# Shared weights rounded early, x tiles loaded early, and the final sums gathered into freed weight memory

**Profiler page.** How to read it: one execution, slowest core, us unless ns; L and a number is a source line. 1 busy time by engine, 2 the same in 40 slices (tenths; PEclk the granted TensorE clock), 3 DMA queues, 4 the chain that set the end, 5 groups by cost and what they waited for, 6 DMA issues and landing times.

```text
span 2239.7 us, 32858 instructions; the slowest of 8 cores (2217.3 to 2239.7 us)
## 1 busy us (share of the span) xinstructions
PE 2002.5 (89%) x13695; PEld 834.3 (37%) x13792; DVE 616.3 (28%) x660; ACT 1353.6 (60%) x1587; POOL 286.7 (13%) x523
## 2 busy tenths in 40 slices
PE   5999999999999898998989898999987399989984
PEld 2444444444422222222222222222222266556531
DVE  4444345343520111112021111102021122222255
ACT  3555555554389898998989999999920022112110
POOL 2000000000011222212130111001010011101022
PEclk9999999999999899999999999999999699999999
DMA  9866666655392672729354351500055975644588
GB/s 149 188 149 159 150 141 163 144 138 137 112 169 57 140 124 73 145 53 186 74 132 114 98 148 54 158 16 1 1 201 174 207 235 175 205 175 161 173 277 282
DMA packets 144932, 315.80 MB, mean 141 GB/s; under 512 B 64144, under 2 KB 96912, under 8 KB 133264
## 3 DMA queue, kind: packets, MB, share of 16 engines
q0 software_dynamic: 23040, 123.79, 29.0%
q1 hardware_dynamic: 121744, 189.90, 26.5%
HBM read 310.96 MB, written 136.31 MB: 200 GB/s over the span
## 4 chain that ended last, share of the span: by engine, by line
PE 47%; ACT 25%; issue 14%; DMA 11%; DVE 2%; ACTq 0%; SPq 0%; POOL 0%; PEldq 0%; DVEq 0%; PEld 0%; POOLq 0%
ACT qw L1056 22%; PE psK L668 9%; PE psV L680 6%; PE psS L769 4%; PE psGx L877 4%; PE psUx L877 4%; PE psD L905 3%; DMA y<-xr 3%; PE psO L789 2%; PE psK L748 2%; ACT x L967 2%; DMA r_spill<-xr 2%; DMA qw<-wgu_d,widx 2%; PE psGx L917 2%; PE psUx L917 2%
## 5 line engine op out<-in xcount | busy, mean ns | idle before, releaser
L1056 ACT ACTIVATE qw<-psS 128x1024 bf16<-128x1024 f32 (+1 forms) x1056 | 964.6, 1149 | 49.2 <-PE psS L769 48.1
L769 PE MATMUL psS<-qw,kring 64*128 64x512 bf16 (+15 forms) x2560 | 417.5, 350 | 80.2 <-ACT qw L1056 78.4
L789 PE MATMUL psO<-qw,vring 128*64 128x512 bf16 (+15 forms) x2560 | 339.8, 355 | 19.6 <-DVE cw L1324 11.5
L1066 ACT ACTIVATE sg<-psGx 128x512 bf16<-128x512 f32 x78 | 46.6, 597 | 405.6 <-PE psUx L877 303.7
L769 PEld LDWEIGHTS psS<-qw,kring 64*128 64x128 bf16 x2560 | 106.3, 93 | 437.5 <-ACT qw L1056 391.6
L802 PE MATMUL psL<-qw,ones_blk 128*32 128x512 bf16 (+12 forms) x2560 | 231.8, 352 | 1.8
L668 PE MATMUL psK<-xnp,wk_sb 128*128 128x512 bf16 x978 | 223.6, 379 | 4.4 <-ACT kev L987 1.8
L680 PE MATMUL psV<-wv_sb,xnp 128*128 128x512 bf16 x1000 | 224.3, 379 | 2.2
L527 POOL TENSOR_TENSOR qw<-qw,msk_sb 128x128 bf16<-128x128 bf16 (+1 forms) x288 | 114.4, 400 | 825.6 <-ACT qw L1056 823.6
L1318 DVE COPY l_sb<-psL 128x512 f32<-128x512 f32 (+1 forms) x32 | 22.1, 690 | 689.8 <-PEq L834 689.8
L987 ACT CAST kev<-psK 128x512 bf16<-128x512 f32 x128 | 74.7, 585 | 138.2 <-PE psK L668 133.2
(11 more groups left out here) (195 smaller groups left out, 1615.1 us busy)
## 6 DMA issues: line engine op xcount, KB each, us to landing
ys<-ysb SPq DMA_DIRECT2D x46, 512.0 KB, 4.7
qw<-x_o POOLq DMA_DIRECT2D x16, 1024.0 KB, 9.6
k_spill<-kev SPq DMA_DIRECT2D x32, 512.0 KB, 4.2
v_spill<-vev SPq DMA_DIRECT2D x32, 512.0 KB, 6.5
kring<-k_spill SPq DMA_DIRECT2D x8, 2048.0 KB, 11.0
vring<-v_spill SPq DMA_DIRECT2D x8, 2048.0 KB, 27.9
wgu_d<-wexp POOLq DMA_DIRECT2D x16, 1024.0 KB, 23.2
xch<-x_b POOLq DMA_DIRECT2D x15, 1024.0 KB, 10.9
```

Of the source, the lines that this page charges most:

```text
L769: ins = t.matmul(psS[n % 2][:, h * 512 + c0: h * 512 + c0 + 512 - q0], kring[rb][h * 64:h * 64 + 64, kt * 128:kt * 128 + 128], q_sb[h * 64 ...
L789: t.matmul(psO[q % 2][h * 64:h * 64 + 64, q0:512], vring[rb][:, kt * 128 + h * 64: kt * 128 + h * 64 + 64], pt[n % 5][:, h * 512 + c0: h * ...
L1056: a.activation(bass.AP(qw, 8 * T + (n % 5) * 1024, [[QW, 128], [512, 2], [1, wide]]), bass.AP(psS[n % 2], 0, [[1024, 128], [512, 2], [1, w ...
```

**Timings so far.**

| what | value |
|---|---|
| median of 3 runs | 2240.16 us (2233.94 to 2246.05) |
| the profiled execution | 2241.6 us, span 2239.7 us on its slowest core |
| spans of the 8 cores | 2217.3 to 2239.7 us |
| PE busy | 2002.5 us (89%) |
| ACT busy | 1353.6 us (60%) |
| DVE busy | 616.3 us (28%) |
| DMA moved | 315.80 MB, mean 141 GB/s |

**Reference program.**

```python
xn = layernorm(x)
# attention: 16 heads of 64, causal
q, k, v = xn @ Wq, xn @ Wk, xn @ Wv
ctx = softmax(mask(q @ k.T / 8)) @ v
attn = ctx @ Wo + bo
# experts: 8 of width 512, best 2 per token by sigmoid score
out = sum over e of where(token chose e, mlp_e(xn) * wmean[e], 0)
# shared expert of width 1024
out = out + silu(xn @ sg.T) * (xn @ su.T) @ sd.T
y = x + attn + out
```

**Patch.** The three shared weights are rounded to bf16 into a new DRAM tensor `wsh_d` by GpSimd's queue in groups 16 to 21 of attention; they are then loaded from there by SyncE's queue, one each at blocks 0, 1 and 2, where before GpSimd's queue loaded and rounded all three after the output projection, ahead of the weights of block 2. The bias `bo` and the first seven x tiles are loaded while the last pair of heads runs (their memory now lies where the first of the two key and value buffers was). For the last stage, 13 of the 16 tiles from `r_spill` go into memory of the expert weights and inputs that is used up, each with its own place, and the three last tiles of the first half stay in their buffers and are not stored; the gathers have four pairs of buffers in place of two. In the second half of that stage VectorE adds the shared expert's result first, and the gathered results one tile later.

```diff
         for i in range(2):
             kring.append(sb(m, f"kring{i}", [128, PFX], BF16))
             vring.append(sb(m, f"vring{i}", [128, PFX], BF16))
+        l_sb = sb(m, "l_sb", [128, 512], F32)
+        rl_sb = sb(m, "rl_sb", [128, 512], F32)
+        xf = [sb(m, f"xf{i}", [128, D], F32) for i in range(2)]
...
@@ -238,13 +240,24 @@
         suw = cw[:, 8 * 2 * IE:16 * 2 * IE]
         sdw = cw[:, 16 * 2 * IE:16 * 2 * IE + 8 * D]
         xr = [sb(m, f"xr{i}", [128, D], F32) for i in range(3)]
+        gat = [sb(m, f"gat{i}", [128, D], F32) for i in range(4)]
+        bo_sb = sb(m, "bo_sb", [1, D], BF16)
...
+
+        free = [wgu[1][:, i * 2048:(i + 1) * 2048] for i in range(4)]
+        free += [wdn[1][:, i * 2048:(i + 1) * 2048] for i in range(2)]
+        free += [wgu[0][:, i * 2048:(i + 1) * 2048] for i in range(4)]
+        free += [xsT[1][:, :], xsT[0][:, :], wdn[0][:, 0:2048]]
+        home = [0, 1, 2, 3, 8, 9, 10, 11, 12, 13, 4, 14, 15]
+        res = {tt: mem.bitcast(F32) for tt, mem in zip(home, free)}
+        for tt in (5, 6, 7):
+            res[tt] = xr[tt % 3][:, :]
+        pairs = [(gat[0], gat[1]), (gat[2], gat[3]), (ysb[0], ysb[1]), (ysb[2], ysb[3])]
         xr = xr + gat
...
+        def round_shared(k):
+            src = (sgwT, suwT, sdwT)[k // 2]
+            at = k % 2 * 64 * 8 * D
+            g.dma_start(out=bass.AP(wsh_d, (k // 2) * 128 * 8 * D + at,
+                                    [[8 * D, 64], [2048, 4], [1, 2048]]),
+                        in_=bass.AP(src, at, [[8 * D, 64], [2048, 4], [1, 2048]])
+                        ).then_inc(s_wsh, 16)
+
...
-
+            elif q < 2 * NE + 6:
+                round_shared(q - 2 * NE)
+            if q == NGRP - 3:
+
+                g.wait_ge(s_pav, 7 * NUH)
+                g.dma_start(out=bo_sb[:, :], in_=bo[:, :]).then_inc(s_bo, 16)
 
         g.wait_ge(s_pav, 8 * NUH)
-        g.wait_ge(s_ctx, NGRP)
-        g.dma_start(out=bo_sb[:, :], in_=bo[:, :]).then_inc(s_bo, 16)
 
...
             load_down(b)
-
-        g.wait_ge(s_o, 2 * NQT)
-        for dst, src in ((sgw, sgwT), (suw, suwT), (sdw, sdwT)):
-            g.dma_start(out=dst, in_=src[:, :]).then_inc(s_shw, 16)
-
         load_gate_up(2)
...
             g.wait_ge(s_xst3[i], 16 * len(range(i, NQT, 7)))
         for tt in range(NQT):
-            if tt >= 2:
-                g.wait_ge(s_c1, tt - 1)
-                g.wait_ge(s_c2, tt - 1)
+            if tt >= 4:
+                g.wait_ge(s_c1, tt - 3)
+                g.wait_ge(s_c2, tt - 3)
             for k, idx in enumerate((idx1, idx2)):
                 g.indirect_dma_start(
-                    out=gat[2 * (tt % 2) + k][:, :], out_offset=None, in_=ys[:, :],
+                    out=pairs[tt % 4][k][:, :], out_offset=None, in_=ys[:, :],
                     in_offset=bass.IndirectOffsetOnAxis(ap=idx[:, tt:tt + 1], axis=0)
-                    ).then_inc(s_gat[tt % 2], 16)
+                    ).then_inc(s_gat[tt % 4], 16)
...
         def choices(tt):
-            k = NQT + HT + tt
-            v.wait_ge(s_gat[tt % 2], 32 * (tt // 2 + 1))
-            v.wait_ge(s_xl[slot(k)], 16 * used(k))
-            v.scalar_tensor_tensor(xr[slot(k)][:, :], gat[2 * (tt % 2)][:, :], coef1[:, tt:tt + 1],
-                                   xr[slot(k)][:, :], ALU.mult, ALU.add).then_inc(s_c1, 1)
+            first, second = pairs[tt % 4]
+            v.wait_ge(s_gat[tt % 4], 32 * (tt // 4 + 1))
+            if tt < HT and tt in home:
+                v.wait_ge(s_res[tt], 16)
+            v.scalar_tensor_tensor(res[tt], first[:, :], coef1[:, tt:tt + 1],
+                                   res[tt], ALU.mult, ALU.add).then_inc(s_c1, 1)
             v.wait_ge(s_c1, tt + 1)
-            v.scalar_tensor_tensor(xr[slot(k)][:, :], gat[2 * (tt % 2) + 1][:, :],
-                                   coef2[:, tt:tt + 1],
-                                   xr[slot(k)][:, :], ALU.mult, ALU.add).then_inc(s_c2, 1)
+            v.scalar_tensor_tensor(res[tt], second[:, :], coef2[:, tt:tt + 1],
+                                   res[tt], ALU.mult, ALU.add).then_inc(s_c2, 1)
+
+        def shared_last(tt):
+            v.wait_ge(s_res[tt], 16)
+            for hc in range(2):
+                v.wait_ge(s_d, 2 * d_at[("s", tt // 4, tt % 4)] + hc + 1)
+                half = res[tt][:, hc * 512:hc * 512 + 512]
+                v.tensor_tensor(half, psD[hc][:, :], half, ALU.add).then_inc(s_shd, 1)
 
         v.wait_ge(s_coef, 4)
+        v.wait_ge(s_shd, 2 * HT)
         tail = [(tb, ic) for tb in range(NCHO // 2, NCHO) for ic in range(8)]
         for n, (tb, ic) in enumerate(tail):
             shared_hidden(tb, ic)
             if n % 2 == 1 and n // 2 < HT:
                 choices(n // 2)
         for tt in range(HT, NQT):
-            choices(tt)
-            v.wait_ge(s_c2, tt + 1)
-            k = NQT + HT + tt
-            for hc in range(2):
-                v.wait_ge(s_d, 2 * d_at[("s", tt // 4, tt % 4)] + hc + 1)
-                half = xr[slot(k)][:, hc * 512:hc * 512 + 512]
-                v.tensor_tensor(half, psD[hc][:, :], half, ALU.add).then_inc(s_shd, 1)
+            shared_last(tt)
+            if tt > HT:
+                v.wait_ge(s_shd, 2 * tt)
+                choices(tt - 1)
+        v.wait_ge(s_shd, 2 * NQT)
+        choices(NQT - 1)
...
                          ).then_inc(s_ring[rb], 16)
 
+        sy.wait_ge(s_mm, 256)
         load_pair(0)
-        sy.wait_ge(s_mm, 256)
-        for tt in range(2):
-            sy.dma_start(out=xf[tt][:, :], in_=x_own[tt * 128:(tt + 1) * 128, :]
-                         ).then_inc(s_xf[tt], 16)
         sy.wait_ge(s_sc, 1)
         sy.wait_ge(s_idx, 3)
         sy.wait_ge(s_wmean, 1)
         load_pair(1)
+        for tt in range(2):
+            sy.dma_start(out=xf[tt][:, :], in_=x_own[tt * 128:(tt + 1) * 128, :]
+                         ).then_inc(s_xf[tt], 16)
         for tt in range(2, NQT):
...
 
-        sy.wait_ge(s_pav, 8 * NUH)
-        sy.wait_ge(s_ctx, NGRP)
+        sy.wait_ge(s_pav, 7 * NUH)
...
         HT = NQT // 2
         for k in range(7):
             tile_from(k)
+        sy.wait_ge(s_pav, 8 * NUH)
+        sy.wait_ge(s_ctx, NGRP)
         sy.wait_ge(s_xsd, 16 * NBLK)
...
         def store_shared(tt):
             k = NQT + tt
-            sy.wait_ge(s_shd, 2 * (tt + 1))
-            sy.dma_start(out=r_spill[tt * 128:(tt + 1) * 128, :], in_=xr[slot(k)][:, :]
-                         ).then_inc(s_xst3[slot(k)], 16)
-            tile_from(k + 3)
+            if tt + 3 < HT:
+                sy.wait_ge(s_shd, 2 * (tt + 1))
+                sy.dma_start(out=r_spill[tt * 128:(tt + 1) * 128, :], in_=xr[slot(k)][:, :]
+                             ).then_inc(s_xst3[slot(k)], 16)
+                tile_from(k + 3)
+
+        def load_result(tt):
+            last = NQT + tt if tt < HT else tt
+            sy.wait_ge(s_xst3[slot(last)], 16 * used(last))
+            sy.dma_start(out=res[tt], in_=r_spill[tt * 128:(tt + 1) * 128, :]
+                         ).then_inc(s_res[tt], 16)
...
@@ -1569,27 +1603,43 @@
         for b in range(NBLK):
             if b + 2 < NBLK:
                 load_inputs(b + 2)
+
+            if b == 0:
+                sy.wait_ge(s_o, 2 * NQT)
+                sy.wait_ge(s_wsh, 96)
+            if b < 3:
+                sy.dma_start(out=(sgw, suw, sdw)[b],
+                             in_=bass.AP(wsh_d, b * 128 * 8 * D, [[8 * D, 128], [1, 8 * D]])
+                             ).then_inc(s_shw, 16)
             if b == 4:
                 for k in range(NQT, NQT + 3):
                     tile_from(k)
+
+            if b == NBLK - 2:
+                sy.wait_ge(s_gu, gu_at[("r", NBLK - 2, 1)] + 1)
+                for tt in home[0:4]:
+                    load_result(tt)
+            if b == NBLK - 1:
+                sy.wait_ge(s_d, 2 * d_at[("r", NBLK - 2, 1)] + 2)
+                for tt in home[4:6]:
+                    load_result(tt)
+                sy.wait_ge(s_gu, gu_at[("r", NBLK - 1, 1)] + 1)
+                for tt in home[6:12]:
+                    load_result(tt)
             for kind, tb, i in beside(b):
                 if kind == "d":
                     store_shared(tb * 4 + i)
             store_outputs(b)
+        sy.wait_ge(s_d, 2 * d_at[("r", NBLK - 1, 1)] + 2)
+        load_result(home[12])
 
...
         for tt in range(NQT):
-            k = NQT + HT + tt
-            if tt < HT:
-                sy.wait_ge(s_c2, tt + 1)
-            else:
-                sy.wait_ge(s_shd, 2 * (tt + 1))
-            sy.dma_start(out=y[tt * 128:(tt + 1) * 128, :], in_=xr[slot(k)][:, :]
-                         ).then_inc(s_xst3[slot(k)], 16)
-            if tt + 3 < NQT:
-                tile_from(k + 3)
-        for k in range(2 * NQT + HT - 3, 2 * NQT + HT):
-            sy.wait_ge(s_xst3[slot(k)], 16 * used(k))
+            sy.wait_ge(s_c2, tt + 1)
+            sy.dma_start(out=y[tt * 128:(tt + 1) * 128, :], in_=res[tt]
```

(22 more changed lines are left out.)

**Predicted.** After attention the kernel was taken to wait mostly for transfers. Savings of 11 (projection), 38 (expert blocks) and 20 us (last stage) sum to 69 us off 2240, so 2171 us, 8 in 10 between 2150 and 2195.

**After the run.** Run time went down by 2.8%.

The new kernel is faster: ratio of the new time to the old 0.9724 (95% interval 0.9648 to 0.9799), which on the old median of those runs, 2241.44 us, is 2179.6 us. The profiled execution took 2170.89 us. In two of the four timed executions one die ran at a lower granted clock; their median of 2207.02 us contains these, and the ratio leaves them out.

A forecast was written before the change was run, and what follows sets the result against it.

The forecast's parts named there:

- 11 us for the projection: Output projection after attention: loading bias and x tiles during attention takes 3.5 MB off the queue, first store about 11 us sooner.
- 38 us for the blocks of the experts: Expert blocks: moving the shared weights' rounding into attention saves 38 of the 45 us on the chain before block 2.
- 20 us for the last stage: Last stage: deeper gathers, results loaded earlier and VectorE's new order save 20 us.
- queue order: Expert blocks: block 2's weights stand behind three rounding loads of the shared expert, 44.86 us on the chain.
- The bias's wait: Start of the projection: TensorE first waits 6.55 us for the bias, before the chain runs through the stores.
- gathers set a step of 6.6 us per tile: Last stage: the gathers set the step, 6.6 us per tile, with DMA engines at 0.89 and 283 GB/s.
- The 95 us from first gather to end: Last stage: some 28 MB must still move, about 95 us at near 300 GB/s.
- The fear that rounding there would hold up the last pair of heads: Attention: shared rounding delays the last heads' load some 100 us, attention waits 60 to 80 us, total about 2255; slower 0.02.
- The reason given for the place: Attention: the rounding moves there because its last slices move almost nothing.

**Why the prediction was right.**

It forecast 2171 us, between 2150 and 2195; the measured ratio of 0.9724 on 2241.44 us gives 2179.6 us, and the profiled execution took 2170.89 us. The forecast was a sum of three terms, 11 us for the projection, 38 us for the blocks of the experts and 20 us for the last stage. Measured, as medians of the eight cores, they are 17.2, 30.2 and 16.6 us. All three places were the right ones, but that the sum of 64.1 us is near the 69 us forecast is partly luck, because the sizes erred in both directions, and in two of the three the prediction named the wrong transfer, or only one of two.

**Main cause.** The largest part is the wait of TensorE in front of block 2, which the early rounding and the new loads of the shared weights removed: it was 34 to 40 us on the eight cores and is 2 to 5 us. With the three shared weights loaded and rounded as in the old kernel, and all else of the change kept, the blocks took 375.5 us instead of 341.2 us, the wait was back at 36 to 43 us, and the kernel stood at 0.9845 of the old time instead of 0.9724.

**The blocks, 38 us forecast, 30.2 us measured.** The prediction put the wait down to queue order: the fetch of block 2's weights behind three rounding loads on GpSimd's queue. The loads were the cause, but not by queue order alone. The inputs of block 2, on SyncE's queue, took 46.4 us to land in the old kernel, and the fetch 44.9 us. On the slowest core the inputs landed 0.8 us after the fetch, and TensorE restarted 0.1 us after them; with the old loads put back alone they landed 6.3 us after the fetch there. From 1750 to 1784 us, inside the wait, 333 packets of GpSimd's queue and 338 of SyncE's went through the DMA engines. Over the whole wait a packet of the first held an engine for 1.49 us and one of the second for 0.18 us. With the rounded weights in one batch on GpSimd's queue there were 452 packets of one queue against 463 of the other in 23 us. The Trainium skill, "DMA: Bandwidth & Descriptors", section "Queues, rings and completion order", says that each engine goes round-robin between its queues, a packet at a time. The traces agree, with the counts just given. So in these runs the queue with short packets was slowed by the other's long ones, and how long the loads' packets are and what stands behind the loads both count:

| shared weights | one batch | one per block |
|---|---|---|
| from f32, rounded by the load | 375.5 us | 360.7 us |
| rounded in attention | 350.7 us on GpSimd's queue, 353.2 us on SyncE's | 341.2 us (new kernel, SyncE's queue) |

Rounding early is worth 24.8 us with the batch kept, spacing 14.8 us with f32 kept, and both together 34.3 us. Which queue carries the batch makes no gain: on SyncE's the wait merely moved from block 2 to block 3. Whether one load per block on GpSimd's queue would do as well in bf16 was not tried.

The forecast of 38 us was too high because it was taken from the 44.86 us between the fetch's issue and its landing, of which TensorE waited only 36 us, and because the waits do not go to nothing: 2 to 5 us are left in front of block 2, where the fetch, which moves almost nothing, takes 12.9 us to land beside the first of the new loads, and up to 7 us in front of block 4 or 5.

The stretch of low clock that came with the wait is gone too: TensorE was busy 13.99 of 50 us at a granted clock of 0.62 there, and is now busy 47.72 of 50 us at 0.95.

**The projection, 11 us forecast, 17.2 us measured.** The mechanism was right: the stores set the pace, and the first of them lands sooner when x tiles do not compete with it. It landed 21.1 us after the stage's start instead of 36.8 us. With the x tiles again loaded after attention, the stage took 84.6 us instead of 72.9 us, so with the bias early they are worth 11.7 us, near the size forecast. The rest, 5.5 us, was left out of the sum. The bias's wait, 6.55 us on the chain, does not give it through an earlier first store: with the bias early and the x tiles late that store was issued 11.8 us after the start, and 11.0 us in the old kernel, for VectorE then waited for its x tile. What goes with the rest is the removal of GpSimd's wait for the last context tile, which lets the weights of the first two blocks start some 7 us sooner. That is argued from the traces, not shown by a run.

**The last stage, 20 us forecast, 16.6 us measured.** The prediction said that gathers set a step of 6.6 us per tile, and that what remained would be the engines' rate for some 28 MB, about 95 us near 300 GB/s. The first is half of it: in the old kernel gathers ended VectorE's waits for the first two to four of the last eight tiles, and the tiles read back from `r_spill` ended the others. The change acted on both. Without the deeper gathers it loses most of its gain: with two pairs of buffers and all else kept the stage took 121.5 us instead of 110.8 us. What the deeper gathers would give with the read-backs left in the stage was not tried, and neither was how the remaining 5.9 us divide between read-backs and VectorE's order.

The end of the stage is not set by the rate either. From 2125 to 2150 us the DMA engines are at 0.74 and 236 GB/s, VectorE is busy 20.99 of 25 us, and the step is 3.8 us, near the 3.9 us that VectorE's four operations per tile take (two of 0.69 and two of 1.28 us); only the last one or two tiles wait for gathers. The 95 us from first gather to end came out at 98 us with other factors than the ones given: on the slowest core 25.2 MB at 257 GB/s. The prediction also missed a cost of the early read-backs: they are issued on the same queue just ahead of the store of the last block's results, that store takes 11.08 us where it took 5.89 us, and the first gather comes 12.6 us after the start of the stage instead of 10.7 us.

**Attention.** The fear that rounding there would hold up the last pair of heads had no ground: the projection starts at 1640.1 us where it started at 1640.2 us. The reason given for the place does not fit it, though: the prediction pointed to the last slices of attention, which move almost nothing, but the rounding was issued from 1151 to 1296 us, where the old kernel moved 98 to 148 GB/s.

**What to carry to other kernels.**

When an engine waits for a transfer, read the landing times of everything issued in that stretch, on every queue, before blaming the queue in which it stands: here a second transfer, on a queue that held none of the slow loads, was as late, and on the slowest core it was the last. Convert weights early, where nothing waits for the DMA engines, and then spread the loads, each behind the transfers that the next step needs; each measure alone left 10 to 20 us of the 34 on the table. When a step repeats, read what ends the wait in every repetition, not in the first two. A wait that a change drops in passing needs a term of its own in the sum, and a run of its own behind it.

**What the runs showed of the hardware.**

Loads that round f32 to bf16 on the way landed some 14 to 15 us apart for 2 MB each (counted in bf16), about 8 us apart when the source was bf16 already, both in a batch of three with other traffic in flight. While two queues had packets waiting, as many packets of each went through (333 and 338 in 34 us), whatever their lengths: 14.4 KB on average in one, 3.7 KB in the other. A fetch by index that moves almost nothing (a block with the same expert) took 12.9 us to land while a 2 MB load was in flight on the other queue, and 13.1 us beside three; with hardly any other traffic one landed in 2.1 us.
